# A decoder layer on one core: where the inverted softmax sums are spread over the partitions

**Profile.** One profiled execution on the slowest core, in us unless ns is written; L12 is line 12 of the kernel. 1 busy time (PEld: TensorE's weight loads), 2 busy tenths in 40 slices (PEclk: granted clock), 3 DMA queues, 4 the chain that ended last, 5 costly groups with the idle time before them and its releaser, 6 DMA issues.

```text
span 676.3 us, 10609 instructions
## 1 busy us (share of the span) xinstructions
PE 592.5 (88%) x3554; PEld 412.1 (61%) x3554; DVE 508.8 (75%) x1309; ACT 403.2 (60%) x987; POOL 161.9 (24%) x172
## 2 busy tenths in 40 slices
PE   2958599998999899998999999998999989997854
PEld 2655467756766667756766667656776656755532
DVE  3874798688976888688966998688966978466345
ACT  1542588177943788177943788087844787158703
POOL 3064205210251205310242006300351002520000
PEclk9969799999999999999999999999999999998987
DMA  8800030001200030001200020002010020000000
GB/s 314 303 1 32 1 125 1 1 1 38 105 1 0 1 142 1 1 0 44 98 1 1 16 96 32 1 2 73 37 32 1 16 94 1 1 1 0 2 16 16
DMA packets 13542, 27.97 MB, mean 41 GB/s; under 512 B 1136, under 2 KB 9904, under 8 KB 12464
## 3 DMA queue, kind: packets, MB, share of 16 engines
q1 hardware_dynamic: 13488, 27.29, 11.3%
HBM read 25.09 MB, written 2.20 MB: 40 GB/s over the span
## 4 chain that ended last, share of the span: by engine, by line
PE 54%; DVE 25%; issue 11%; ACT 4%; POOL 4%; DMA 1%; SPq 0%; DVEq 0%; POOLq 0%; ACTq 0%
PE bank L653 7%; PE bank L848 6%; PE bank L863 6%; PE bank L877 5%; PE bank L907 5%; PE bank L744 4%; PE bank L702 3%; PE bank L767 3%; PE bank L680 3%; DVE negmax L1465 3%; DVE hmax L1540 3%; PE bank L645 2%; DVE hid L1533 2%; PE bank L936 2%; DVE q_stats L1236 1%
## 5 line engine op out<-in xcount | busy, mean ns | idle before, releaser
L573 POOL TENSOR_TENSOR decay<-decay,cb 128x512 f32<-128x512 f32 x32 | 52.5, 1659 | 189.0 <-DVE cb L1347 188.9
L1127 ACT ACTIVATE pbuf<-bank,negmax 128x256 f32<-128x256 f32 x192 | 88.8, 478 | 10.9 <-DVE negmax L1465 8.5
L1465 DVE TENSOR_REDUCE negmax<-bank 128x4 f32<-128x1024 f32 x48 | 58.6, 1221 | 21.3 <-PE bank L848 20.0
L1065 ACT ACTIVATE qbuf<-bank,k_shift,k_rstd 128x512 f32<-128x512 f32 x16 | 12.4, 776 | 101.1 <-DVE k_shift L1247 101.1
L1137 ACT ACTIVATE pbuf<-bank 128x512 f32<-128x512 f32 x96 | 57.6, 600 | 16.9 <-PE bank L863 16.3
L863 PE MATMUL bank<-ident,pbuf 128*128 128x128 f32 x384 | 61.7, 283 | 6.0 <-ACT pbuf L1127 2.8
L1307 DVE SCALAR_TENSOR_TENSOR conv<-bank,cols,conv 128x255 f32<-128x255 f32 (+1 forms) x144 | 60.5, 474 | 3.2 <-ACT conv L1002 3.1
L863 PEld LDWEIGHTS bank<-ident,pbuf 128*128 128x128 f32 x384 | 41.6, 142 | 30.8 <-issue 18.1
L848 PE MATMUL bank<-kT,qT 64*128 64x256 f32 x384 | 54.4, 402 | 0.7 <-ACT pbuf L1127 0.3
L680 PE MATMUL bank<-xnT,w_in 128*128 128x256 f32 x192 | 51.8, 405 | 0.0
L877 PE MATMUL bank<-pbuf,vals 128*64 128x256 f32 x384 | 49.9, 388 | 1.6 <-ACT pbuf L1137 1.5
(11 more groups left out here) (203 smaller groups left out, 1269.8 us busy)
## 6 DMA issues: line engine op xcount, KB each, us to landing
dta_all<-dta_scratch SPq DMA_DIRECT2D x8, 1024.0 KB, 4.7
head_all<-head_scratch SPq DMA_DIRECT2D x8, 512.0 KB, 5.6
x_sb<-in_x SPq DMA_DIRECT2D x8, 256.0 KB, 4.4
c_sb<-in_ctx SPq DMA_DIRECT2D x8, 256.0 KB, 6.0
out<-y_out SPq DMA_DIRECT2D x8, 256.0 KB, 2.2
w_in<-in_in_proj_t SPq DMA_DIRECT2D x1, 1288.0 KB, 6.9
pbuf<-in_w_gate_t SPq DMA_DIRECT2D x1, 1024.0 KB, 13.8
hbuf<-in_w_up_t SPq DMA_DIRECT2D x1, 1024.0 KB, 13.7
```

The costliest lines, as they stand in the source:

```text
L573: pool.tensor_tensor(segment(decay, u), segment(decay, u), cb[:, 2 * c * P:(2 * c + 1) * P][:, None, :].to_broadcast([P, 4, P]), ALU.mult) ...
L1127: last = act.activation(prob[:, n % 2, t, :], score_banks(b, n // 2)[:, n % 2, t * TOKENS:(t + 1) * TOKENS], ACT.Exp, bias=negmax[:, n, t: ...
L1465: dve.tensor_reduce(negmax[:, 2 * p:2 * p + 2, :], score_banks(b, p)[:, :, :].rearrange("p h (t j) -> p h t j", t=NT), op=ALU.max, axis=AX ...
```

**Timings so far.**

| what | value |
|---|---|
| time, median of 3 runs | 677.45 us (676.35 to 678.25) |
| profiled execution: time, span | 678.06 us, 676.3 us |
| PE busy | 592.5 us (88%) |
| DVE busy | 508.8 us (75%) |
| ACT busy | 403.2 us (60%) |
| POOL busy | 161.9 us (24%) |
| share of the chain that ended last | PE 54%, DVE 25%, issue 11%, ACT 4%, POOL 4%, DMA 1% |
| mean granted TensorE clock | 0.971 of full speed |

**Computes.**

```python
sim = jnp.einsum('bhid,bhjd->bhij', q, k)
attn = jax.nn.softmax(sim, axis=-1)
out = jnp.einsum('bhij,bhjd->bhid', attn, v)
out = out.transpose(0, 2, 1, 3).reshape(x.shape[0], x.shape[1], INNER)
return out @ Wo + bo
```

**Patch.** For batches 0 to 6, hm copies the transposed inverses once, unmasked, to SBUF (irow). The SP queue stores them in a DRAM scratch, and two broadcasting DMAs read them back to all partitions, into inv, which lies in the first three of the four probT buffers. The divisions read inv in place of PSUM, and hb is left out. Batch 7 still goes through hb. The broadcasts wait until the last product with the values (hw5) has been done, and the copies of the next batch's turned probabilities into these three buffers wait for the divisions. TensorE's steps m22 and k5b no longer wait for the divisions. All the lists of steps are put in a new order.

```diff
+        irow = qbuf[0:GROUPS * 32, NT * QK:NT * QK + P]
+        inv = pbuf[:, 2:2 + GROUPS, :, :].rearrange("p g j t -> p g (j t)")
...
+            def spread_inverses(b):
+                sp_.wait_ge(*at(rrow_ready, b, 1))
+                sp_.wait_ge(*at(inv_spread, b))
+                sp_.dma_start(inv_scratch.rearrange("g r t -> (g r) t"), irow).then_inc(inv_stored[0], 16)
+                sp_.wait_ge(*at(inv_stored, b, 16))
+                sp_.wait_ge(*at(o_psum, b, PAIRS))
+                for i in range(2):
+                    sp_.dma_start(inv[QDIM * i:QDIM * (i + 1), :, :].rearrange("p g (c t) -> p g c t", c=GROUP),
+                                  inv_scratch[:, GROUP * i:GROUP * (i + 1), :].partition_broadcast(QDIM)).then_inc(inv_spread[0], 16)
...
                     load_x(i + 1)
                     load_c(i + 1)
+                if 0 < i < BATCH:
+                    spread_inverses(i - 1)
...
             def m22(b):
-                if b >= 1:
-                    pe.wait_ge(*at(oT_ready, b - 1, GROUPS))
...
             def k5b(b):
                 if b >= 1:
-                    pe.wait_ge(*at(oT_ready, b - 1, 1))
+                    pe.wait_ge(*at(rrow_ready, b - 1, 1))
...
             def hb(b):
-                if b < BATCH - 1:
-                    pe.wait_ge(*at(xdt_ready, b + 1, 1))
-                    pe.wait_ge(*at(xw_ready, b + 1, 1))
-                else:
-                    pe.wait_ge(*at(hid_ready, b))
+                pe.wait_ge(*at(hid_ready, b))
...
             def copy_prob(n):
+                    if n < GROUPS:
+                        act.wait_ge(*at(oT_ready, b, 0))
...
             def hm(b):
                 dve.wait_ge(*at(rrow_psum, b, 1))
-                dve.wait_ge(*at(inv_psum, b))
+                if b < BATCH - 1:
+                    dve.wait_ge(*at(inv_stored, b))
+                    dve.tensor_copy(irow, C2[0:GROUPS * 32, 0:P]).then_inc(rrow_ready[0], 1)
+                    return
...
             def divide(g):
                 def step(b):
-                    dve.wait_ge(*at(inv_psum, b, 1))
+                    if b < BATCH - 1:
+                        dve.wait_ge(*at(inv_spread, b, 32))
+                        dve.wait_ge(*at(o_copied, b, g + 1))
+                        inverses = inv[:, g, :]
+                    else:
+                        dve.wait_ge(inv_psum[0], 1)
+                        inverses = (C2, C3, A0)[g][:, :]
                     dve.tensor_tensor(oT[:, 2 * g:2 * g + 2, :], oT[:, 2 * g:2 * g + 2, :],
-                                      (C2, C3, A0)[g][:, :].rearrange("p (m t) -> p m t", m=2), ALU.mult).then_inc(oT_ready[0], 1)
+                                      inverses.rearrange("p (m t) -> p m t", m=2), ALU.mult).then_inc(oT_ready[0], 1)
```

The parts of the lists of one turn that bear on this (a number behind the dash is a further shift in turns):

```diff
 "pe"
-  ... hw4-1 ht10-1 m18b-1 ht11-1 k3 hw5-1 hr-1 m23a-1 hb-1 k5 o2a o2b m22-1 m23b-1 k5b k11 k11b f3 k9 ...
+  ... ht10-1 ht11-1 hr-1 k3 hw4-1 hw5-1 m18b-1 k5 m23a-1 m23b-1 m22-1 o2a o2b k5b k11 k11b k9 f3 ...
 "dve"
-  ... hd-1 hm-1 m0 k0 hu0-1 hu1-1 hu2-1 k6 o3 m22-1 f0 m24-1 q0 k7 k6b k8 f2 ...
+  ... hd-1 hm-1 m0 m19b-1 m20b-1 hu0-1 hu1-1 hu2-1 m22-1 k6 m24-1 k0 q0 o3 f0 k6b k7 k8 f2 ...
```

More of the change, by code:

```diff
@@ L351, in decoder_layer @@
         inv_psum = e("inv_psum")
+        inv_stored = e("inv_stored", 16)
+        inv_spread = e("inv_spread", 32)
         oT_ready = e("oT_ready", GROUPS)
@@ L376, in decoder_layer @@
         head_scratch = nc.dram_tensor("head_scratch", [HEADS, P], F32).ap()
+        inv_scratch = nc.dram_tensor("inv_scratch", [GROUPS, 32, P], F32).ap()
         def segment(array, u):
@@ L387, in decoder_layer @@
         ORDER = {
[3 rows of a table removed]
-                   "f11b f13a m5 f13b mx0 q9 mx1 hs0 mx2 m12 ht0 hs1 ht1 mx3").split(),
[3 rows of a table removed]
-                    "w8 m7 q8 w9 ma0 q10 ma1 q10c he0 he1 m12 hc0 mh0 ma2 hc1 he2 ma3 he3 mh1").split(),
[5 rows of a table removed]
-                    "f10a f7b q6 f10b f12a q6b w5 q7 f12b").split(),
-            "pool": ("mp3-15 q2-8 m21-7 mp0-10 q1-7 q6-11 m1-6 mp1-16 k7-9 k6-12 k1-6 mp2-13 m22-14 mc0-26 m3-8 "
-                     "f1-24 mc1-10 q7-11").split(),
[3 rows of a table added]
+                   "f13b q9 mx0 hs0 mx1 mx2 m12 ht0 hs1 ht1 mx3 mx4").split(),
[4 rows of a table added]
+                    "he0 he1").split(),
[5 rows of a table added]
+                    "k8 f2 m2 f4 f2s k10 q2 f50 f51 f6 f52 f6b f53 f7 f10a w5").split(),
+            "pool": ("k6-12 m3-9 mp0-9 m1-6 m21-7 q6-8 k7-7 q1-6 mp2-14 k1-6 q2-7 mp3-16 mp1-15 q7-11 mc0-28 m22-14 "
+                     "mc1-8 f1-25").split(),
         }
@@ L409, in decoder_layer @@
         FIRST = {
-            "pe": ("m3 k3 m5 mx0 mx1 k5 m12 mx2 mx3 mx4 mx5 k5b m9a m13 m9b m15a k9 m15b w3 m18a m18b m23a m23b m22 "
+            "pe": ("m3 m5 mx0 mx1 mx2 k3 m12 mx3 mx4 k5 mx5 k5b m9a m9b m13 m15a k9 w3 m15b m18a m18b m23a m23b m22 "
                    "k11 k11b q3 q5 q5b q9").split(),
[L412 to L417, removed]
+            "act": ("m4 m7 ma0 ma1 k4 m12 mh0 mh1 ma2 ma3 ma4 w0 w1 mh2 mh3 ma5 mh4 m10a mh5 w2 m10b k7 k8 md0 md1 "
+                    "k10 md2 md3 m21a m21b q4 k10c q7 w7 q8 q10 k12a q10c k12b").split(),
+            "dve": ("m0 m2 k0 m6 k2 mn2 mn3 mn4 mn5 mn6 mn7 m7a mn8 mn9 mn10 mn11 mn12 mn13 mn14 mn15 m7b m7c m16 "
+                    "m8a mi0 k6 m8b m8c m10a mi1 m10b m10c k6b k7 m11a m11b m14 k8 mi2 mi3 mi4 wf mi5 ms0 ms1 m17a "
+                    "ms2 ms3 m17b m17c m19a m20a m19b m20b w3 k10 m22 m24 q0 q2 w4 q6 q6b q7 q8 q10").split(),
+            "pool": ("m1 k1 m3 k6 k7 mp0 mp1 mc0 mp2 mp3 mc1 m21 m22 q2 q1 q6 q7").split(),
         }
         LAST = {
[5 rows of a table removed]
-                   "hw5@7 hr@7 hb@7 f13b@6 o2a@7 o2b@7 f3@7 f50@7 f51@7 f52@7 f53@7 f11a@7 f11b@7 f13a@7 f13b@7").split(),
[5 rows of a table removed]
-                    "hc10@7 hg1@7 hc11@7 hg2@7 f50@7 f51@7 f52@7 f53@7 f9a@7 f9b@7").split(),
[7 rows of a table removed]
-                    "f51@7 f6@7 f52@7 f6b@7 f53@7 f7@7 f7b@7 f10a@7 f10b@7 f12a@7 f12b@7 f14@7").split(),
[7 rows of a table removed]
-                     "f1@6 k7@7 q6@7 q2@7 q7@7 f1@7").split(),
[5 rows of a table added]
+                   "hw5@7 hb@7 o2a@7 o2b@7 f3@7 f50@7 f51@7 f52@7 f53@7 f11a@7 f11b@7 f13a@7 f13b@7").split(),
[6 rows of a table added]
+                    "f51@7 f52@7 f53@7 f9a@7 f9b@7").split(),
[8 rows of a table added]
+                    "f10a@7 f10b@7 f12a@7 f12b@7 f14@7").split(),
[7 rows of a table added]
+                     "q1@7 q2@7 k7@7 q6@7 q7@7 f1@7").split(),
         }
```

**Predicted.** TensorE was taken as the limit at the end of a turn. The sum was 677.45 - 7.4 (products) - 1.4 (waits) + 1 (trip) = 669.7 us, between 661 and 680, with 0.70 for faster by over 0.3%.

**Effect.** Change in run time: +3.1%.

The changed kernel takes 699.2 us (median of 4, 697.2 to 700.1) against 677.2 us for the kernel before in the same comparison: a ratio of 1.031, 95% interval 1.029 to 1.033. It is 22 us slower. The profiled execution spans 698.0 us.

What follows compares the result with a forecast made beforehand.

Steps and rivals of the forecast that it cites:

- The products: End of a turn, TensorE: six spreading matmuls of 1.06 us go in seven of eight batches, saving 7.4 us.
- The waits ahead of the transpose: TensorE waits 0.61 us for ScalarE's copy before the last value product; 0.2 us a turn saved, 1.4 us in all.
- The trip: Store, broadcasts and divisions before the output projection: 7 to 8 us, just hidden by 8.3 us of work; about 1 us added.
- The forecast's own way to the other side: Store and broadcasts 1 us longer each, divisions delay statistics; TensorE waits 2 us a turn, about 684 us; slower given 0.20.
- The lists: The new order of steps across the kernel changes other waits, which could not be priced; taken as even.

**Why the prediction was wrong.**

The forecast was 669.7 us, faster; the time was 699.2 us, slower. The main cause: the trip of the inverses through DRAM, a store and two broadcast reads, is long (10.6 us from their transpose to the output projection where the old lists were kept), and the new lists of steps, which cover it, take away work that had covered other waits of TensorE. Without the trip, the new lists alone took 693.6 us against 678.6 us for the kernel before in that comparison (ratio 1.021), and the trip in them added the other 6 us. The products that went were worth nothing.

- **The products: minus 7.4 us forecast, 0 measured.** The six matmul instructions stood on the chain with 1.06 us a turn, and the sum took them all off. With the products taken out in the old lists and nothing put in their place, the kernel took 678.3 us against 678.6 (95% interval of the ratio 0.998 to 1.002). VectorE's list (the inverses' copy, two sets of statistics, three divisions) came to its end at nearly the same moment as TensorE's products and key projection; without the products TensorE waited 7.1 us in all for the divisions, against 1.4 us before. In four of the first six turns a short VectorE instruction on this path took about 1 us in place of 0.17 and ended together with one of GpSimd's, and the wait was 1.0 to 1.6 us; in the other two it was 0.22 us, and these turns were 0.8 us shorter than before. This is the first step that failed: a place on the chain that ended last is a price only as far as the next path is shorter.
- **The waits ahead of the transpose: minus 1.4 us forecast, plus 8 us measured** (part of the 15 us of the lists). The 0.61 us that the sum took for TensorE's wait is the length of ScalarE's copy; TensorE's own wait ahead of the last value product was 0.25 us in that turn and 1.5 us in all, so there was little to save. The sum read the moved transpose as relief. But it waits for ScalarE's last copy just as the value product did, and now two sets of transposes and the inverses' transpose follow each other with nothing else between: two waits of 0.78 us a turn, and 13.0 us in all for ScalarE's copies against 4.1 before. With TensorE's, ScalarE's and VectorE's order of before put back in that stretch, still without the trip, the time fell from 693.6 to 685.5 us and the five middle turns, from the transpose of batch 1 to that of batch 6, from 386.4 to 375.4 us.
- **The trip: 1 us forecast, 5.6 to 6.8 us measured** as the difference of the kernels with and without it in the new lists. The mechanism was right: in one turn it took 8.7 us from the end of the last value product to the output projection, where 7 to 8 were forecast (0.59 issue, which the sum had left out, 5.95 broadcast, the rest divisions and gaps), and TensorE had 7.8 us of work there, where about 8.3 were forecast. It waited 0.6 to 2.4 us a turn, 7.7 us in seven turns, in place of 0.1 to 0.2 us a turn. The two longest waits, 1.58 and 2.42 us, are those of the two turns in which the store landed only after the last value product. Only the size was off. With the trip in the old lists, which leave 4.5 us of work between the transpose and the output projection, the kernel took 729.2 us, 51 us more than without it. The forecast's own way to the other side, 2 us of waiting a turn and 684 us, thus came true by about half and was not the main cause.
- **The lists: taken as even, 15 us measured.** This is the largest term, and the sum put it at nothing. Some 8 us are the stretch ahead of the transpose, told above. The remaining 7 us lie in the opening and closing turns: with that stretch put back, the five middle turns are as short as before (375.4 against 377.5 us), and without it the new lists took 8.2 us more than the kernel before outside these turns, by the profiles. Putting back the stretch behind the output projection as well won nothing (686.0 us against 685.5). In batch 7, which still uses the products, the changed kernel has its last value product behind the transpose and waits 2.1 us for the divisions in place of 1.1, and its output projection takes 7.1 us in place of 5.4, at a granted clock of 0.73 in place of 1.00. Which entries of the lists make up the 7 us was not tried; this part of the cause stays open.

The trip is two DMAs in a row. The 48 KB store took 1.53 us on the chain of a turn with the old lists (2.0 us median in the changed kernel), the issue of a broadcast 0.59 us, and its landing 5.5 us in the median. In the changed kernel the store lands behind other work in five of seven turns, and the issue and the broadcast are what the chain shows. The Trainium skill, page "DMA: Bandwidth & Descriptors", section "Two DMAs through the same engine are not ordered", says that a DMA that reads what an earlier one wrote has to be issued after the earlier one's completion has been waited for. The kernel does so, and the trace with the old lists agrees on what is seen: there the issue of the first broadcast begins 0.02 us after the store has landed.

**What to carry to other kernels.**

Before counting an instruction on the chain as a gain, take it out alone, or follow the next path to the same point: here 1.06 us a turn on TensorE's chain hid a path on VectorE that ended at nearly the same moment. When a product is replaced by a DMA trip, the price is the work that has to be moved to cover the trip, and one has to look at the waits which that work covered where it stood. The same filler cannot cover two waits: without the trip, a sum and an output product of the mixer, moved from ahead of the output projection to behind it, saved 5.6 us of waiting there and cost 6.2 us ahead of it.

**What the runs showed of the hardware.**

TensorE's granted clock fell in some turns behind waits that came close together. In the changed kernel, after the two waits of 0.78 us ahead of the transpose of the inverses, this stretch of one turn shows a granted clock of 0.56 of full, mostly the 1.2 GHz level (us, busy us and count of PE, PEld, DVE, ACT and POOL, granted clock, DMA share, GB/s):

```profile
353.00:356.90 3.90, 3.90 (x25) 2.23 (x25) 1.34 (x7) 1.54 (x3) 0.00 (x0) 0.56 0.42 140
```

The sixteen matmul instructions of the last two value products there took 3.47 us; in the next turn, with the same waits ahead of it, they took 1.95 us at full clock. It happened in two of six turns, the two longest (79.2 and 79.3 us against 77.6 to 78.4); in the other of the two they took 3.16 us. The Trainium skill, page "TensorE: Matmul & The Clock Gate", section "What's actually happening", says that the clock gate follows how busy the array has been of late; the trace agrees as far as it goes, with the half level right behind these waits, but in the other four turns the same waits cost no clock.

VectorE and GpSimd met in one place. In the old lists without the products and without the trip, a VectorE instruction on 128x2 elements (TENSOR_SCALAR) took 0.97 to 1.05 us in four of the first six turns, and each time it ended within 0.03 us of a GpSimd instruction on 128x512 elements (TENSOR_TENSOR) that had started before it. In the two turns in which GpSimd's instruction came later, VectorE's took 0.17 us. That the one held up the other is read from these ends; no run moved it.
